# More buffers of scaled banks, later tower weights, and the sum of relu(c1) over d in two fp32r parts

### Which function is being tuned?

```python
e = jnp.stack([tbl_0[ids[:, 0]], ..., tbl_31[ids[:, 31]]], axis=1)   # [1024, 32, 32]: b, field, d
prev, outs = e, []
for W in (filter_0, filter_1):
    z = jnp.einsum('bhd,bmd->bhmd', e, prev)
    b, h, m, d = z.shape
    cur = jax.nn.relu(jnp.einsum('bpd,pn->bnd', z.reshape(b, h * m, d), W[0]))
    prev = cur
    outs.append(cur)
z = jnp.sum(jnp.concatenate(outs, axis=1), axis=-1)                  # [1024, 256]
h = jnp.concatenate([z, dense_ctx], axis=1)
h = jnp.maximum(h @ W_top1 + b_top1, 0.0)
h = jnp.maximum(h @ W_top2 + b_top2, 0.0)
y = h @ W_top3
```

### What does the change do?

Six buffers of scaled banks take the place of four; five lie in `scaled_t`, and the sixth in the memory of the first layer's raw weights `w0_raw`, free by then. The tower weights are loaded only after the first layer of all chunks is done. relu(c1) is written by ScalarE as an fp32r high part `z1h`, VectorE makes the low part `z1l`, and two fp32r matmuls sum them, where one float32 matmul did before; the matrix of zeros and ones is now fp32r as well (`rounded` holds it). There is one buffer of z1 where there were two, the sum of chunk c - 1 is made in chunk c, and the places of this work in the last chunk are others.

```diff
@@ -58,7 +58,7 @@
 GROUPS1 = F // HPB
 BANKS1 = GROUPS1 * BLOCKS
 RING = 6
-SUMS = 4
+SUMS, SUMS_OWN = 6, 5
 WARM = 20
 FIRST_WARM = 5
 KEEP_WARM = (4, 2, 1)
@@ -72,10 +72,10 @@
 OWNER_LAST = "AAADADAD" "ADADADAD" "AAADDAAD" "ADAADADD"
 
 
-PE_TILE, PE_16, PE_Z1, PE_ECOL = (14, 16, 18, 20), 22, 12, 30
-ACT_HI, ACT_16, ACT_ECOL, ACT_C0, ACT_KEEP, ACT_Z1 = (5, 7, 8, 11), 12, 31, 23, 27, 30
+PE_TILE, PE_16, PE_Z1, PE_ECOL = (14, 16, 18, 20), 22, 28, 30
+ACT_HI, ACT_16, ACT_ECOL, ACT_C0, ACT_KEEP, ACT_Z1 = (5, 7, 8, 11), 12, 31, 23, 27, 21
 DVE_PROD, DVE_P16, DVE_LO, DVE_LO16 = (3, 5, 6, 8), 9, (10, 12, 13, 15), 16
-DVE_HALVE, DVE_C0, DVE_Z0 = 15, 24, 29
+DVE_HALVE, DVE_C0, DVE_Z0, DVE_Z1 = 15, 24, 29, 22
 FIRST_LATE = 4
 DMA_ADDS = (0, 1, 2, 3, 6)
 POOL_GATHER = (0, 1, 2, 3)
@@ -83,7 +83,7 @@
 
 POOL_LO = [(0, 2), (0, 2)] + [()] * LAST
 
-LAST_HALVE, LAST_Z1, LAST_ZT, LAST_TURN, LAST_KEEP = 7, 22, 23, 26, 29
+LAST_HALVE, LAST_Z1, LAST_Z1_LOW, LAST_Z1_ADD, LAST_ZT, LAST_TURN, LAST_KEEP = 7, 17, 19, 24, 26, 28, 29
 LAST_FINISH = (18, 24, 30)
 
 
@@ -162,7 +162,7 @@
         w1_raw = sb("w1_raw", [P, F, N])
         w0_raw = sb("w0_raw", [P, 2 * TILES0 + 1, N])
         consts_raw = sb("consts_raw", [P, C_ALL], U8)
-        rounded = sb("rounded", [P, C_ROW], F32R)
+        rounded = sb("rounded", [P, C_IDENT], F32R)
         fixed = sb("fixed", [P, C_ALL - C_ROW])
         f1h = sb("f1h", [P, F, N], F32R)
         f1l = sb("f1l", [P, F, N], F32R)
@@ -174,8 +174,15 @@
 
         def head_row(c):
 
-            at = (LAST - 1 - c) * GATHERS
-            return fixed[:, at:at + HEAD_ROWS]
+            at = C_ROW + (LAST - 1 - c) * GATHERS
+            return rounded[:, at:at + HEAD_ROWS]
+
+        spare_sums = w0_raw[:, 0:(SUMS - SUMS_OWN) * 2 * HPB].rearrange("p (s k x) n -> p s k x n", k=2, x=HPB)
+
+        def sums_of(at):
+
+            x = at % SUMS
+            return scaled_t[:, x] if x < SUMS_OWN else spare_sums[:, x - SUMS_OWN]
 
         w0a, w0b, w16 = w0_raw[:, 0:TILES0], w0_raw[:, TILES0:2 * TILES0], w0_raw[:, 2 * TILES0]
 
@@ -203,11 +210,12 @@
 
         acc_dve = sb("acc_dve", [P, 2, BLOCKS, 2, N])
         acc_pool = sb("acc_pool", [P, 2, BLOCKS, HPB, N])
-        scaled_t = sb("scaled_t", [P, SUMS, 2, HPB, N])
+        scaled_t = sb("scaled_t", [P, SUMS_OWN, 2, HPB, N])
         c1 = sb("c1", [P, 2, BLOCKS, N])
 
 
-        z1 = sb("z1", [P, 2, BLOCKS, N])
+        z1h = sb("z1h", [P, BLOCKS, N], F32R)
+        z1l = sb("z1l", [P, BLOCKS, N], F32R)
         z1_head = sb("z1_head", [HEAD_ROWS, COLS])
         zsum = sb("zsum", [P, 2, BC])
 
@@ -237,8 +245,8 @@
         filled, mac_done, scaled, pool_added, halved, joined, c1_ready, z1_ready = (
             sem(x) for x in ("filled", "mac_done", "scaled", "pool_added", "halved", "joined", "c1_ready",
                              "z1_ready"))
-        z0_summed, z1_added, z1_kept, z1_turned, z1_summed, last_added = (
-            sem(x) for x in ("z0_summed", "z1_added", "z1_kept", "z1_turned", "z1_summed", "last_added"))
+        z0_summed, z1_added, z1_kept, z1_turned, z1_summed, last_added, z1_hi = (
+            sem(x) for x in ("z0_summed", "z1_added", "z1_kept", "z1_turned", "z1_summed", "last_added", "z1_hi"))
         h1_sum, h1_ready, h2_sum, h2_ready, y_sum, y_ready, stored = (
             sem(x) for x in ("h1_sum", "h1_ready", "h2_sum", "h2_ready", "y_sum", "y_ready", "stored"))
         h1_ready_dve, h2_ready_dve = sem("h1_ready_dve"), sem("h2_ready_dve")
@@ -267,6 +275,7 @@
             def load_tower():
                 sp.wait_ge(f1_lo, GROUPS1 - len(F1_POOL))
                 sp.wait_ge(f1_lo_pool, len(F1_POOL))
+                sp.wait_ge(c0_ready, len(RUNS))
                 sp.dma_start(wt1_sb, wt1.rearrange("(t p) n -> p t n", p=P)).then_inc(tower_in, 16)
                 sp.dma_start(wt2_sb, wt2.rearrange("(t p) n -> p t n", p=P)).then_inc(tower_in, 16)
                 sp.dma_start(wt3_sb, wt3).then_inc(tower_in, 16)
@@ -354,7 +363,7 @@
                     wait_added(at - back)
                 first = 2 if TURN[c, banks[0]] == 1 else 0
                 s = acc_pool[:, c % 2, k:k + len(banks), first:]
-                more = scaled_t[:, at % SUMS, 0:len(banks), first:]
+                more = sums_of(at)[:, 0:len(banks), first:]
                 if at in BY_DMA:
                     nc.gpsimd.dma_start(s, more, accum_op=ALU.add).then_inc(dma_added[at % SUMS], 16)
                 else:
@@ -413,9 +422,9 @@
             def relu_c1(c):
 
                 act.wait_ge(c1_ready, c + 1)
-                if c >= 2:
-                    act.wait_ge(z1_added, c - 1)
-                nc.scalar.activation(z1[:, c % 2], c1[:, c % 2], ACT.Relu).then_inc(z1_ready, 1)
+                if c >= 1:
+                    act.wait_ge(z1_added, c)
+                nc.scalar.activation(z1h[:], c1[:, c % 2], ACT.Relu).then_inc(z1_hi, 1)
 
             def keep_z1():
                 act.wait_ge(z1_added, LAST)
@@ -471,7 +480,7 @@
                     old = at - SUMS
                     if old >= 0 and place == 0:
                         act.wait_ge(dma_added[old % SUMS] if old in BY_DMA else pool_added, ADDED[old])
-                    dst = scaled_t[:, at % SUMS, place]
+                    dst = sums_of(at)[:, place]
                 start = acc_pool[:, c % 2, k]
                 bank = (BANKS1 * c + i) % RING
                 for x in range(HPB):
@@ -529,7 +538,7 @@
                 nc.scalar.activation(f1h[:, hs], w1_raw[:, hs], ACT.Copy).then_inc(f1_hi, 1)
 
             act.wait_ge(const_in, 16)
-            nc.scalar.activation(rounded[:], consts_raw[:, 0:C_ROW], ACT.Copy).then_inc(consts_ready, 1)
+            nc.scalar.activation(rounded[:], consts_raw[:, 0:C_IDENT], ACT.Copy).then_inc(consts_ready, 1)
             nc.scalar.activation(fixed[:], consts_raw[:, C_ROW:C_ALL], ACT.Copy).then_inc(consts_ready, 1)
             act.wait_ge(f0_in, 16)
             nc.scalar.activation(f16[:], w16, ACT.Copy).then_inc(f0_hi, 1)
@@ -646,6 +655,12 @@
                     nc.vector.scalar_tensor_tensor(out=acc, in0=t, scalar=e, in1=acc,
                                                    op0=ALU.mult, op1=ALU.add).then_inc(mac_done, 1)
 
+            def low_z1(c):
+
+                dve.wait_ge(z1_hi, c + 1)
+                nc.vector.scalar_tensor_tensor(out=z1l[:], in0=c1[:, c % 2], scalar=0.0, in1=z1h[:].bitcast(F32),
+                                               op0=ALU.max, op1=ALU.subtract).then_inc(z1_ready, 1)
+
             def halve(c):
                 for at in range(ADDS_BEFORE[c + 1] - 2, ADDS_BEFORE[c + 1]):
                     dve.wait_ge(dma_added[at % SUMS] if at in BY_DMA else pool_added, ADDED[at])
@@ -678,6 +693,8 @@
                         mac(c, i)
                     if i == (DVE_HALVE if c < LAST else LAST_HALVE) and c > 0:
                         halve(c - 1)
+                    if i == (DVE_Z1 if c < LAST else LAST_Z1_LOW) and c > 0:
+                        low_z1(c - 1)
                     if c < LAST:
                         for item in range(TILES0):
                             if i == DVE_PROD[item] + late:
@@ -784,8 +801,10 @@
                 pe.wait_ge(z1_ready, c + 1)
                 if c == 0:
                     pe.wait_ge(ecol_ready, 2)
-                pe.matmul(misc[0:HEAD_ROWS], head_row(c), z1[:, c % 2].rearrange("p k n -> p (k n)"),
-                          start=c == 0, stop=c == LAST - 1).then_inc(z1_added, 1)
+                pe.matmul(misc[0:HEAD_ROWS], head_row(c), z1h[:].rearrange("p k n -> p (k n)"),
+                          start=c == 0, stop=False)
+                pe.matmul(misc[0:HEAD_ROWS], head_row(c), z1l[:].rearrange("p k n -> p (k n)"),
+                          start=False, stop=c == LAST - 1).then_inc(z1_added, 1)
 
             def turn_z1():
                 pe.wait_ge(z1_kept, 1)
@@ -859,10 +878,8 @@
                         contract_16(1)
                     if c < LAST and i == PE_ECOL:
                         turn_ecol(c + 1)
-                    if i == PE_Z1 and c >= 2:
-                        add_z1(c - 2)
-                    if c == LAST and i == LAST_Z1 + 3:
-                        add_z1(LAST - 1)
+                    if i == (PE_Z1 if c < LAST else LAST_Z1_ADD) and c > 0:
+                        add_z1(c - 1)
                     if c == LAST and i == LAST_TURN:
                         turn_z1()
 
```

### What did one profiled run look like?

One profiled execution on the slowest core, in us unless ns is written; L12 is line 12 of the kernel. 1 busy time (PEld: TensorE's weight loads), 2 busy tenths in 40 slices (PEclk: granted clock), 3 DMA queues, 4 the chain that ended last, 5 costly groups with the idle time before them and its releaser, 6 DMA issues. The chain is left out here.

```text
span 259.9 us, 3843 instructions; the slowest of 8 cores (255.4 to 259.9 us)
## 1 busy us (share of the span) xinstructions
PE 242.4 (93%) x1021; PEld 184.6 (71%) x1021; DVE 211.8 (81%) x595; ACT 200.2 (77%) x679; POOL 153.6 (59%) x119
## 2 busy tenths in 40 slices
PE   7698978999994999999989999999969999979997
PEld 6476766888773768886868688768846688748585
DVE  1578999889990999879975999599956999559991
ACT  4367979899746986999489978998559978869711
POOL 5735656545865269845868378825535374979630
PEclk9979999999996799999999999999999999999999
DMA  5337876964982793858583975589963428210000
GB/s 122 102 90 208 199 143 104 276 164 71 252 198 45 159 237 73 169 102 226 116 170 69 224 166 123 105 205 235 225 141 68 71 40 163 52 32 0 0 3 0
DMA packets 19417, 33.45 MB, mean 129 GB/s; under 512 B 2242, under 2 KB 8900, under 8 KB 19396
## 3 DMA queue, kind: packets, MB, share of 16 engines
q0 software_dynamic: 7856, 15.21, 34.0%
q1 hardware_dynamic: 11396, 17.41, 23.0%
q10 hardware_dynamic: 144, 0.59, 0.8%
HBM read 17.61 MB, written 0.92 MB: 71 GB/s over the span
## 5 line engine op out<-in xcount | busy, mean ns | idle before, releaser
L646 DVE SCALAR_TENSOR_TENSOR acc_dve<-ring,ecol,acc_dve 128x128 f32<-128x128 f32 x448 | 122.1, 341 | 26.0 <-PE ring L840 16.1
L484 ACT ACTIVATE scaled_t<-ring,ecol 128x128 f32<-128x128 f32 x384 | 110.0, 407 | 32.8 <-DMA acc_pool<-scaled_t 19.7
L838 PE MATMUL ring<-f1l,c0h 128*128 128x512 f32 x256 | 105.0, 410 | 9.2 <-ACT scaled_t L484 5.7
L840 PE MATMUL ring<-f1h,c0l 128*128 128x512 f32 x256 | 101.8, 398 | 0.0
L839 PE MATMUL ring<-f1h,c0h 128*128 128x512 f32 x256 | 101.8, 398 | 0.0
L838 PEld LDWEIGHTS ring<-f1l,c0h 128*128 128x128 f32 x256 | 48.9, 191 | 31.9 <-ACT scaled_t L484 9.6
L361 POOL TENSOR_TENSOR acc_pool<-acc_pool,scaled_t 128x1024 f32<-128x1024 f32 (+2 forms) x28 | 50.1, 1790 | 22.0 <-DMA acc_pool<-scaled_t 18.3
L359 POOL DMA_DIRECT2D acc_pool<-scaled_t x35 | 36.3, 1045 | 43.8 <-ACT scaled_t L484 39.6
L840 PEld LDWEIGHTS ring<-f1h,c0l 128*128 128x128 f32 x256 | 48.8, 190 | 11.4
L839 PEld LDWEIGHTS ring<-f1h,c0h 128*128 128x128 f32 x256 | 49.0, 191 | 9.8
L484 ACT ACTIVATE acc_pool<-ring,ecol 128x128 f32<-128x128 f32 x128 | 41.5, 405 | 0.0
(11 more groups left out here) (112 smaller groups left out, 177.0 us busy)
## 6 DMA issues: line engine op xcount, KB each, us to landing
acc_pool<-scaled_t POOLq DMA_DIRECT2D x21, 512.0 KB
eshift<-scratch SPq DMA_DIRECT2D x28, 256.0 KB, 5.1
e<-scratch SPq DMA_DIRECT2D x21, 256.0 KB, 5.0
acc_pool<-scaled_t POOLq DMA_DIRECT2D x14, 256.0 KB
w_raw<-in_w SPq DMA_DIRECT2D x8, 256.0 KB, 8.1
scratch<-emb SPq DMA_DIRECT2D x14, 64.0 KB
w_raw<-in_wt SPq DMA_DIRECT2D x1, 768.0 KB
w_raw<-in_w ACTq DMA_DIRECT2D x1, 576.0 KB
```

Of the source, the lines that this page charges most:

```text
L484: one = nc.scalar.activation(into, ring[:, bank, x * N:(x + 1) * N], ACT.Copy, scale=ecol[:, c, k * F + h + x:k * F + h + x + 1])
L646: nc.vector.scalar_tensor_tensor(out=acc, in0=t, scalar=e, in1=acc, op0=ALU.mult, op1=ALU.add).then_inc(mac_done, 1)
L838: pe.matmul(o, ch, f1l[:, h:h + HPB], start=True, stop=False)
L840: pe.matmul(o, cl, f1h[:, h:h + HPB], start=False, stop=True).then_inc(filled, 1)
```

### What were the times without the change?

| | before |
|---|---|
| time, median of 3 runs (lowest to highest) | 263.74 us (263.11 to 264.91) |
| time of the profiled execution, and its span | 262.04 us, 259.9 us |
| TensorE matmul busy | 242.4 us (93%) |
| VectorE busy | 211.8 us (81%) |
| ScalarE busy | 200.2 us (77%) |
| GpSimd busy | 153.6 us (59%) |
| granted TensorE clock of the slowest core, mean | 0.98 |

### Did it help?

The edit saved 3.4% of the run time.

| | before | changed |
|---|---|---|
| time, median | 263.43 us (4 runs, 262.3 to 264.91) | 253.97 us (4 runs, 253.23 to 254.89) |
| ratio, 95% interval | | 0.9655 [0.9617, 0.9693] |
| both once more, on one chip with the later experiments | 261.25 us (19 runs) | 254.20 us (4 runs), ratio 0.9705 [0.9649, 0.9761] |
| span of the profiled execution, slowest core | 259.9 us | 252.8 us |
| mean of the eight cores' spans | 257.9 us | 249.9 us |

The changed kernel is 3.0 to 3.5% faster: 7.1 us in the one comparison, 9.5 in the other.

The account below looks back on a forecast made before the run. TensorE was taken to set the pace mid-run, held up by short stalls for ring banks ScalarE had not freed. 263.7 - 4 (shorter sum) - 3.5 (buffers) + 1 (VectorE's subtractions) = 257.2 us, range 252.5 to 262.

Parts of the forecast that it names:

- The term for the buffers: Middle chunks: most of ScalarE's 19.7 us waits for DMA adds should go; 3.5 of 5.7 us reaching TensorE counted as gained.
- The term for the shorter sum: Sum of relu(c1) on TensorE: 1.17 us becomes 0.46 us in each of seven chunks; 4 us counted as saved.
- The feared opposite: Chunk 6: late tower weights meet its DMA adds, the last doubles from 4.52 to 9 us, time about 267 us.
- The cost on VectorE: One 128x512 subtraction per chunk, seven at about 0.65 us, 4.6 us of work; 1 us counted as lost.

### Why was the prediction right or wrong?

The time fell into the range (252.5 to 262 us) and the direction was right; 6.5 us had been forecast, 9.5 were measured, and 7.1 in the later comparison. The terms of the sum came out quite differently, some higher and some lower, so that the closeness of the total is partly luck. Stage times below are means of the eight cores, cut at the transposes that TensorE makes behind bank 30 of each chunk; the end is what follows chunk 6.

**The main cause.** Before, ScalarE stood 19.7 us in waits for DMA adds that still read one of four buffers, and TensorE ran out of ring banks: in chunks 2 to 5 it waited 3.9 us for ScalarE (mean of the eight cores). Two more buffers end this: on the slowest core of the changed kernel ScalarE's waits for these adds are zero, in chunks 2 to 5 no core's TensorE waits for ScalarE, and six buffers alone, with nothing else of the change, bring the time from 261.89 to 255.73 us. Chunks 2 to 5 fall by 5.2 us by that alone, 6.4 us in the whole change. The buffers are not the only way to this gain: with four buffers and all else changed the kernel took 255.02 us. ScalarE still waited 14.2 us for the adds there, but TensorE's waits for ScalarE in chunks 2 to 5 were down to 1.1 us.

**The term for the buffers was too small.** It was put at 3.5 us, out of the 5.7 us in which TensorE's matmuls waited for ScalarE. Alone, the buffers are worth 6.2 us (4.9 to 6.6 by the interval), about all of that row and not three fifths of it. The row of the matmuls need not hold the whole stall. In the kernel before, TensorE's weight loads waited longer for ScalarE (engine, line, waited for: us, times, longest us):

```profile
PEld ring L838 <- ACT scaled_t L484: 9.6, 7, 3.7
```

What the gain beyond the 3.9 us of waits in chunks 2 to 5 consists of was not isolated. The granted clock does not explain it: two cores of the kernel before stood at 1.00 all through chunks 2 to 5 and took 112.4 and 113.3 us there, where six buffers alone took 107.9 us on average.

**The term for the shorter sum failed.** The step was: one float32 matmul and its follow-up, 1.17 us, become 0.46 us, so about 4 us are saved. The matmuls did get shorter: 0.65 us with the first one behind a wait, and 0.23 us for the matmul behind them. (The Trainium skill, "FP8 and Floating Point Precision", section TensorE Precision Notes, puts a true float32 matmul at four passes; this trace agrees, with 0.97 us against 0.23.) But the fp32r sum alone, in a kernel with four buffers, early tower weights and the last chunk's old places, took 261.53 us beside 261.25 us before: no gain. It won 3.8 us in chunks 2 to 5, and nearly as much came without it: the other places of relu and sum alone, with the float32 matmul, won 3.3 us there. TensorE waited 1.9 us for ScalarE in these chunks with the fp32r sum and 0.9 us with the float32 one at the same places, so part of what TensorE was spared went into waiting. Where six buffers had ended that wait, the fp32r sum with its places won more: chunks 2 to 5 took 105.5 us with them and 107.9 without. How much of this is the shorter matmuls was not run by itself.

The fp32r sum alone also lost 3.3 us at the end (2.7 us with six buffers). At the old places of the last chunk ScalarE stood 5.1 us at the copy of the sum (1.5 us before), because the sum now waits for VectorE's low part. That part came late, and beside an add of GpSimd it took 1.68 us in place of 0.68. TensorE's granted clock then fell to 0.53 for 7 us, after a stretch in which it had been busy for 6.07 of 10 us. What each of these costs was not isolated. The forecast counted what TensorE is spared and not that the work has become a chain of three engines.

**Late tower weights and moved places were taken for a risk or for nothing.** They decide whether the fp32r sum pays. With four buffers and the fp32r sum, the two together bring the time from 261.53 to 255.02 us; with six buffers from 256.91 to about 254.2 us. With the float32 sum neither was run. By stage, late weights bring chunk 6 from 28 or 29 us to 26 in every pair of kernels, and moved places bring the end from 43 or 44 us to about 41. With late weights the DMA adds issued between 165 and 190 us landed after 6.5 us on average, with early ones after 9.2 us. The feared opposite, late weights that stretch the last DMA add of chunk 6 to 9 us, did not happen: on the chain of the changed kernel it takes 5.37 us, where it took 4.52 before, and the end takes 41.4 us with late weights and 40.9 with early ones. Nor does the price of that fear, 267 us, follow from the longer add: some 4.5 us on top of the forecast 257.2 are 261.7 us.

**The cost on VectorE had a term that was missing.** The seven subtractions are 4.8 us, as forecast from a like operation (4.6 us). Not forecast was that VectorE's 28 products for the first layer get longer. Before, GpSimd's two large adds of a chunk fell into VectorE's own idle time. GpSimd's timeline of the kernel before (start us, us, engine, line, operation, shapes, count, in brackets the idle time before it and what ended it),

```profile
80.45 2.35 POOL L361 TENSOR_TENSOR acc_pool<-acc_pool,scaled_t 128x1024 f32<-128x1024 f32 x1 [4.37 <-DMA acc_pool<-scaled_t]
83.20 2.38 POOL L361 TENSOR_TENSOR acc_pool<-acc_pool,scaled_t 128x1024 f32<-128x1024 f32 x1 [0.40 <-DMA acc_pool<-scaled_t]
```

and VectorE's:

```profile
84.61 2.16 DVE L646 SCALAR_TENSOR_TENSOR acc_dve<-ring,ecol,acc_dve 128x128 f32<-128x128 f32 x8 [7.03 <-PE ring L840]
86.69 1.28 DVE L590 TENSOR_TENSOR prod<-eshift,e 128x512 f32<-128x512 f32 x2
```

VectorE was idle for 7.03 us while the adds ran, and its products began after them. In the changed kernel the adds stand where they stood, but VectorE no longer idles. GpSimd,

```profile
80.42 2.40 POOL L370 TENSOR_TENSOR acc_pool<-acc_pool,w_raw 128x1024 f32<-128x1024 f32 x1 [4.08 <-DMA acc_pool<-scaled_t]
83.07 2.56 POOL L370 TENSOR_TENSOR acc_pool<-acc_pool,scaled_t 128x1024 f32<-128x1024 f32 x1 [0.24 <-DMA acc_pool<-scaled_t]
```

and VectorE:

```profile
79.15 2.16 DVE L655 SCALAR_TENSOR_TENSOR acc_dve<-ring,ecol,acc_dve 128x128 f32<-128x128 f32 x8 [0.70 <-ACT acc_pool L493]
81.23 4.95 DVE L599 TENSOR_TENSOR prod<-eshift,e 128x512 f32<-128x512 f32 x2
```

Two products take 4.95 us in place of 1.28 and end just behind the second add. The stall that the buffers removed had kept the two apart. Over the run the 28 products take 18.5 to 18.6 us on every core with four buffers, none of them more than 0.69 us, and 20.9 to 25.4 us in the changed kernel. When the products were moved forward in the chunk and met the adds in full (31.9 us on average, 9.1 more than in the changed kernel beside it), the kernel lost 4.3 us. At that rate the 4.9 us that the changed kernel's products are longer than before cost about 2.3 us; this is an estimate from those two numbers, and no run took the collision away.

**Why the parts do not add up.** Six buffers alone won 6.2 us, all the rest without them 6.9 us, the whole 7.1 us in the later comparison. Both halves relieve the same wait: TensorE's waits for ScalarE in chunks 2 to 5 fall from 3.9 us to none by the buffers and to 1.1 by the rest, so the second half finds little of it left. Two more things limit the sum. TensorE issues 111 matmuls of 512 columns in a chunk (96 for the ring, 13 for the first layer, 2 for the sum), which at 0.23 us are 25.5 us; chunks 3 to 6 of the changed kernel take 26.0 to 26.4 us each, so little is left to win there. And the buffers bring the collision with them. How much each of these takes is not settled.

### What carries over to other kernels?

Price a change that splits one operation over several engines where their chain has the least slack, here in the last chunk: what it saves in the steady state can be paid back there, and a stall of TensorE can cost once more through its clock. Before a stall is removed, look at what ran during it on engines that share something with the waiting one; that work will run beside it afterwards. Where two parts of a change relieve the same stall, their separate gains are not a sum: run each alone and both together.

### What was not expected of the hardware?

A product of two SBUF tensors on VectorE, 0.68 us, took up to 2.9 us while GpSimd added two SBUF tensors; VectorE's operations on PSUM banks kept their mean (341 ns before, 342 ns after). The subtraction for the fp32r low part met the same: with four buffers and the last chunk's old places it took 1.67 to 1.68 us there on every core (with six buffers 1.13 to 1.15), at the moved places of the changed kernel 0.69 us at most. The Trainium skill, "SBUF — State Buffer", section Who interferes with whom, says that a VectorE instruction with two SBUF inputs contends with a GpSimd instruction that reads SBUF, that the port pair which they share is an exclusive lock, and that the order of issue decides who blocks. The trace agrees: two adds of GpSimd ran from 80.42 to 82.82 and from 83.07 to 85.63 us, and the two products that met them, begun at 81.23 and 83.30 us, each ended about 0.55 us behind an add, at 83.38 and 86.18 us.

TensorE's granted clock fell near the end in each of the three kernels that make the fp32r sum at the last chunk's old places, on all eight cores, to between 0.51 and 0.84 of full speed on average over a stretch of 6 to 8 us. In the kernel before it stayed at 1.00 on all cores from 228 to 248 us. What this costs can be estimated within one run: with six buffers, early tower weights and the sum at the old places, four cores stood at 0.50 (1.2 GHz) for 3.4 us behind chunk 6 and took 42.2 us for that stage on average, and the four others stood there for 6.8 us and took 43.3 us. In the changed kernel the clock is 0.79 from 228 to 236 us on four of the eight cores, and these took 41.4 us for the stage, the four at full clock 41.6. So moving the sum forward shortened this loss, and what is left of it cost nothing that the stage shows.
